# The first 20 gathers read raw rows of x, edge lists are built first, turns use four banks, and the staging copies go

## The chip, the cores and the metric

The kernel runs on one core of a Trainium2 chip. The metric is the device time of one launch in microseconds, the median of several runs; a profiled execution gives the trace. Engines: TensorE (PE, with its weight loads as PEld), VectorE (DVE), ScalarE (ACT), GpSimd (POOL), and SyncE (SP), which issues DMAs only.

## What is computed

x has 3125 rows of 256 float32. There are 50,000 edges, sorted by destination. `xn` is the layer norm of each row of x (mean and variance over 256, no scale or shift). Three branches follow:

- graph: `x_neigh[dst] += w_edge * xn[src]` over all edges, then `xn @ w_self.T + x_neigh @ w_neigh.T`, each row divided by its length;
- linear attention on xn with 8 heads: `K = elu(xn Wk) + 1`, `V = xn Wv`, the sums `K^T V` and `sum K` over all 3125 rows, then per row a query product, an output projection, a layer norm, a two-layer perceptron on `[xn, msg]`, a layer norm, and `xn +` that;
- `x2 = x + graph + attention`, then `x2 + experts(layernorm(x2))`, where each row goes through the 2 best of 6 three-layer experts.

```
xn = _layernorm(x)
x = x + gnn(xn, src, dst, edge_weight, w_self, w_neigh) + mix(xn, Wq, Wk, Wv, Wm, W1, W2, g1, b1, g2, b2)
x = x + ffn(_layernorm(x), router..., expert...)
```

## The kernel before, in words

Rows lie in 25 tiles of 125 (`NT`, `TR`), in 5 groups of 5 (`NG`, `TG`). The edges lie in 400 chunks of 125, four chunks make a "quad" (`QC`), so there are 100 quads. For a chunk, POOL issues one indirect DMA (L567) that fetches 128 rows of the stored `xn_rows` in DRAM, by the source numbers in `src_g`, into one of 20 places of a ring in SBUF (`msg`, 5 quads deep, `RQ`). DVE builds a one-hot matrix of 125 x 64, scaled by the edge weights (`build`, L1151). PE multiplies message rows by one-hot (`agg`, L668), and DVE adds the 64-column result to a window of `accT` (`quad`, L1171). A place of the ring comes free when PE has done its quad: POOL waits for `s_quad` before the gathers of the quad five later. One-hots are built 3 quads ahead (`AHEAD`).

The work falls into stages.

- **Start.** SP loads x into `resid` (10 DMAs). ACT's queue loads sources, destinations and weights, then the last layer's bias (`b3_raw`), and later stores one zero row, `x_rows<-arena`. DVE takes moments of the 25 tiles (L1081, L1085), their inverse roots by a bit trick and three Newton steps (`rsqrt`, L65 to L70), and writes `xn` (L1090): groups 0 and 1 to `rowA`, `rowB`, groups 2 to 4 to the ring itself. SP stores `xn` to DRAM (L483). PE turns each tile (L651) into one of two banks of `ps_row`, ACT copies it to `xnT` (L940). DVE adds xn of groups 2 to 4 into `resid` (`add_rows`, L1097: one instruction of 1280 columns per group), because the ring must be emptied. Then it prepares the edges: destinations less the lowest of their row (L1105 to L1112), small constants, and the turned lists `relT` and `wT` (L1134). The first destination of each quad goes through DRAM and back (`window_starts`, `low_row`: ACT, L945 to L948). POOL starts gathering when all of xn is stored, the three groups are added and all tiles are turned.
- **Key and value turns** (stage 0): a loop over 5 groups; a turn is one tile and one quad. PE computes key and value columns of a tile (L693), ACT takes exp, relu and a copy out of the bank (L962 to L964), DVE makes the key (L1195), PE multiplies key by value (L683) a turn later, and each turn also does one `agg`. PE reads the tile from `colA`, into which SP copies a group of `xnT` at a time (L488, 5 DMAs of 625 KB from SBUF to SBUF). Once a group DVE adds the bias of the last norm to `resid` (L1198, 1280 columns).
- **Mix** (opening, a loop of 4 passes, closing): the rest of the attention branch by an order written out by hand (`STEPS`), with 10, 4 x 15 and 5 quads between its steps.
- **Projection, router and lists, experts**: L813 onwards, after `s_phase`.

Of the kernel before, what the change touches and what calls it, by code (L numbers as in the profile page):

```python
# [27 lines left out]
ALU = mybir.AluOpType  # L28
# [4 lines left out]
LN_EPS = 1e-5  # L33
# [40 lines left out]
def gps_layer_kernel(nc, x, src, dst, edge_w, w_self_t, w_neigh_t, wq, wk, wv, wm, w1, w2, g1c, b1c, g2, b2,  # L74
# [67 lines left out]
    assert QPG0 == TG and QPG0 == RQ and NQ <= 128 and RH == 128  # L142
# [30 lines left out]
    with ctx:  # L173
# [169 lines left out]
        s_stage = sem("s_stage")  # L343
# [77 lines left out]
        xn_rows = [rowA[:, :, :], rowB[:, :, :]] + [msg[:, k * TG:(k + 1) * TG, :] for k in range(NG - 2)]  # L421
        assert RING >= (NG - 2) * TG
# [15 lines left out]
        b3_raw = colB[0:HD + NX, 0, 0:D]  # L438
# [35 lines left out]
        def _(sp):  # L474
# [42 lines left out]
        def _(pool):  # L517
# [28 lines left out]
            nc.gpsimd.tensor_copy(src_g[:, 0:RING], srcT[:, 0:RING]).then_inc(s_src, 1)  # L546
            for g in range(NG):
# [6 lines left out]
            with pool.Fori(0, NQ // RQ // 2) as b:  # L554
                for half in range(2):
                    pool.wait_ge(s_src, 2 * b + (half + 1))
                    for q in range(RQ):

                        hold(pool, "gpsimd", s_quad, 2 * RQ * b + (half * RQ + q + 1))
                        if q == RQ - 1:  # L560

                            other = (1 - half) * RING
                            nc.gpsimd.tensor_copy(src_g[:, other:other + RING],
                                                  srcT[:, bass.ds(2 * RING * b + (half + 1) * RING, RING)]
                                                  ).then_inc(s_src, 1)
                        for c in range(q * QC, (q + 1) * QC):
                            nc.gpsimd.indirect_dma_start(  # L567
                                out=msg_pad[:, c, :], out_offset=None, in_=xn_dram[:, :],
                                in_offset=bass.IndirectOffsetOnAxis(
                                    ap=src_g[:, half * RING + c:half * RING + c + 1], axis=0),  # L570
                            ).then_inc(s_msg[q], 16)
# [61 lines left out]
        def _(pe):  # L633
# [13 lines left out]
            for n in range(NT):  # L647
                pe.wait_ge(s_xn, n + 1)
                pe.wait_ge(s_xnT, 1 + max(n - 1, 0))
                for c in range(KC):  # L650
                    last = nc.tensor.transpose(ps_row[:, n % 2, c * TR:(c + 1) * TR],  # L651
                                               xn_rows[n // TG][:, n % TG, c * 128:(c + 1) * 128], ident[0:TR, 0:TR])
                last.then_inc(s_xn_tr, 1)
# [3 lines left out]
            turn_list(dst_f, ps_big[:, 0, :])  # L657

            def agg(first, qpg, g, q):

                place = q % RQ
# [3 lines left out]
                pe.wait_ge(s_msg[place], 16 * QC * (qpg // RQ) * g + 16 * QC * ((first + q) // RQ + 1))  # L665
                for k in range(KC):
# [10 lines left out]
            with pe.Fori(0, NG) as g:  # L677
                def key_value_product(t):
                    pe.wait_ge(s_key, 1 + TG * g + t + 1)
                    if t == 0:  # L680
                        pe.wait_ge(s_kvsum, 1 + g)
                    for c in range(KC):
                        last = nc.tensor.matmul(ps_row[:, c, 0:129], rowB[:, t, c * 128:(c + 1) * 128],  # L683
                                                v_g[:, t, c, :], start=(t == 0), stop=(t == TG - 1))
                    last.then_inc(s_kvp, 1)

                for t in range(TG):
                    if t == 0:
                        pe.wait_ge(s_xnT, 1 + TG * NG)
                        pe.wait_ge(s_stage, 16 * g + 16)  # L690
                    pe.wait_ge(s_kv_ev, 1 + TG * g + max(t - 1, 0))
                    for c in range(KC):
                        last = nc.tensor.matmul(ps_big[0:TR, t % 2, :], colA[:, c, t * TR:(t + 1) * TR],  # L693
                                                wkv_sb[:, c, :], start=(c == 0), stop=(c == KC - 1))
                    last.then_inc(s_kv_mm, 1)
                    if t:
                        key_value_product(t - 1)
                    agg(0, QPG0, g, t)
                key_value_product(TG - 1)
# [207 lines left out]
        def _(act):  # L907
# [24 lines left out]
            act.dma_start(x2_dram[0:1, :], accT[0:1, 0, 0:D]).then_inc(s_zero_out, 16)  # L932
            act.wait_ge(s_x[NG - 1], 16 * len(SPLIT))
# [4 lines left out]
            for n in range(NT):  # L938
                act.wait_ge(s_xn_tr, 1 + n + 1)
                nc.scalar.copy(xnT[:, :, n * TR:(n + 1) * TR], cols(ps_row[:, n % 2, 0:KC * TR])).then_inc(s_xnT, 1)  # L940


            act.wait_ge(s_edge_ready, 2)
# [603 lines left out]
```

## Time and profile before

| | |
|---|---|
| median of 3 runs | 932.58 us (929.84 to 932.89) |
| profiled execution | 928.89 us, its span 926.8 us |
| busy in the span | PE 797.8, POOL 590.6, DVE 486.0, ACT 226.9 us |
| mean granted TensorE clock | 0.909 |
| gathers (L567) | 400, 387.9 us busy |

The span is from the first to the last instruction; the difference to the execution's time lies around it. A row of a timeline has its start, its length, engine, line, operation, what it writes and reads, how many instructions were merged, and in brackets how long the engine was idle before and for whom. "issue" in that place is time in which the engine waited for nothing that the profile shows.

### The profile page before, as it was taken

The numbers are of one execution on the slowest core, as the hardware profiler recorded it, in microseconds if no ns is written. First come the engines' busy times: TensorE is split into PE (matmuls) and PEld (weight loads), VectorE is DVE, ScalarE is ACT, GpSimd is POOL, SyncE is SP. The second block draws the span as 40 slices with busy tenths as digits, with TensorE's granted clock in tenths as the row PEclk, the third lists the DMA queues.
The fourth block names the chain that finished last, engine by engine and source line by source line (L and its number), as shares of the span: only waits on it lengthen the run. The fifth ranks groups of instructions, "written<-read, shape, count | busy, mean of one in ns | idle before, by whom it ended". The sixth has DMA issues, their size and how long they took to land.

```text
span 926.8 us, 16182 instructions
## 1 busy us (share of the span) xinstructions
PE 797.8 (86%) x4706; PEld 671.0 (72%) x4706; DVE 486.0 (52%) x1640; ACT 226.9 (24%) x662; POOL 590.6 (64%) x604
## 2 busy tenths in 40 slices
PE   0669888887999999899799798999196999999996
PEld 0347565676699798689689777776195888888885
DVE  4845443445246555445456354996763555555552
ACT  1312211210322122122122211444001333333332
POOL 4177777777777777777777761701304677777764
PEclk9999999977899999799799799998556999999998
DMA  7774445333333333333333332353202444545543
GB/s 189 174 196 126 128 130 158 102 104 107 103 108 104 102 108 102 103 105 103 105 103 104 104 101 97 108 156 109 81 1 57 65 76 78 78 73 81 79 63 43
DMA packets 54898, 95.29 MB, mean 103 GB/s; under 512 B 10424, under 2 KB 38080, under 8 KB 54848
## 3 DMA queue, kind: packets, MB, share of 16 engines
q0 software_dynamic: 30720, 68.19, 31.2%
q1 hardware_dynamic: 20728, 22.95, 8.6%
q10 hardware_dynamic: 3400, 3.50, 1.2%
q8 instruction: 29, 0.48, 0.2%
q14 instruction: 21, 0.17, 0.1%
HBM read 73.94 MB, written 17.47 MB: 99 GB/s over the span
## 4 chain that ended last, share of the span: by engine, by line
PE 49%; POOL 25%; issue 12%; DVE 8%; DMA 3%; ACT 1%; POOLq 0%; SPq 0%; DVEq 0%; ACTq 0%
POOL ring L567 24%; PE ps_row L891 8%; PE ps_big L758 7%; PE ps_agg L668 7%; PE ps_agg L891 5%; PE ps_tr L891 3%; PE ps_big L869 3%; PE ps_row L887 2%; PE ps_row L813 2%; PE ps_row L767 2%; DMA resid<-in_x 1%; PE ps_big L725 1%; PE ps_att L869 1%; DMA ring<-xn_rows,src_g 1%; PE ps_row L850 1%
## 5 line engine op out<-in xcount | busy, mean ns | idle before, releaser
L567 POOL DMA_INDIRECT ring<-xn_rows,src_g x400 | 387.9, 970 | 150.5 <-issue 145.9
L668 PEld LDWEIGHTS ps_agg<-ring 125*128 125x128 f32 x1600 | 209.9, 208 | 57.3 <-issue 38.9
L668 PE MATMUL ps_agg<-ring 125*128 125x64 f32 x1600 | 212.4, 291 | 39.1 <-DMA ring<-xn_rows,src_g 35.2
L624 POOL DMA_INDIRECT out_rows<-cols,out_row x60 | 95.0, 1584 | 44.9 <-ACT cols L1063 40.6
L1151 DVE TENSOR_SCALAR ring<-win_iota,rel_g,w_g 125x64 f32<-125x64 f32 x412 | 103.7, 336 | 0.7
L610 POOL DMA_INDIRECT cols<-x_rows,gather_row x60 | 58.9, 981 | 60.6 <-DVE gather_row L1467 34.5
L891 PE MATMUL ps_row<-ew_hl,turned_hl 128*128 x540 | 85.4, 295 | 0.0
L891 PEld LDWEIGHTS ps_row<-ew_hl,turned_hl 128*128 128x128 f32 x540 | 70.3, 190 | 7.7
L1492 DVE TENSOR_TENSOR turned_hl<-ps_big,turned_hl 128x256 fp32r<-128x256 f32 x60 | 25.5, 425 | 78.1 <-ACT turned_hl L1055 78.0
L693 PE MATMUL ps_big<-mix_w,cols 128*125 128x512 f32 x100 | 53.7, 663 | 12.8 <-DMA cols<-arena 12.8
L1253 DVE BATCH_NORM_STATS2 st_g<-rows 125x6 f32<-125x256 f32 x50 | 21.3, 426 | 74.7 <-ACT rows L1006 45.1
L1063 ACT ACTIVATE cols<-ps_row,slot_gate 128x256 f32<-128x256 f32 x60 | 28.4, 474 | 128.2 <-PE ps_row L891 128.2
L1171 DVE TENSOR_TENSOR arena<-arena,ps_agg 128x128 f32 x100 | 28.4, 284 | 58.6 <-PE ps_agg L668 55.5
L597 POOL CAST ew_hl<-raw 128x512 fp32r<-128x512 f32 x18 | 11.3, 630 | 72.4 <-DMA raw<-in_ew 45.9
L758 PE MATMUL ps_big<-arena,mix_w 128*128 (+2 forms) x160 | 55.8, 475 | 1.1 <-ACT cols L992 1.1
L891 PE MATMUL ps_agg<-ew_hl,turned_hl 128*128 x360 | 52.0, 293 | 0.9 <-DVE turned_hl L1492 0.2
L1055 ACT ACTIVATE turned_hl<-ps_big 128x256 fp32r<-128x256 f32 x120 | 39.5, 381 | 49.8 <-PE ps_big L869 49.8
L758 PE MATMUL ps_big<-cols,mix_w 128*128 128x375 f32 (+1 forms) x160 | 49.9, 435 | 0.0
L891 PEld LDWEIGHTS ps_agg<-ew_hl,turned_hl 128*128 128x128 f32 x360 | 45.8, 190 | 5.1 <-issue 4.8
L1000 ACT ACTIVATE cols<-ps_big 128x375 f32<-128x375 f32 (+1 forms) x40 | 17.3, 432 | 130.8 <-PE ps_big L758 130.8
L767 PE MATMUL ps_row<-mix_w,cols 128*125 128x256 f32 x200 | 48.8, 391 | 0.0
L869 PE MATMUL ps_big<-ident,cols 128*128 128x128 f32 x240 | 38.7, 283 | 7.1 <-DMA cols<-x_rows,gather_row 5.5
(227 smaller groups left out, 1224.2 us busy)
## 6 DMA issues: line engine op xcount, KB each, us to landing
ring<-xn_rows,src_g POOLq DMA_INDIRECT x400, 2.8
raw<-in_ew SPq DMA_DIRECT2D x18, 256.0 KB, 2.7
cols<-arena SPq DMA_DIRECT2D x5, 625.0 KB, 4.3
resid<-in_x SPq DMA_DIRECT2D x5, 560.0 KB
x_rows<-rows SPq DMA_DIRECT2D x5, 560.0 KB
out_rows<-resid SPq DMA_DIRECT2D x5, 560.0 KB
xn_rows<-ring SPq DMA_DIRECT2D x3, 560.0 KB
cols<-in_eb SPq DMA_DIRECT2D x2, 768.0 KB, 7.3
```

The costliest lines, as they stand in the source:

```text
L567: nc.gpsimd.indirect_dma_start(out=msg_pad[:, c, :], out_offset=None, in_=xn_dram[:, :], in_offset=bass.IndirectOffsetOnAxis(ap=src_g[:, h ...
L610: nc.gpsimd.indirect_dma_start(out=picked[:, i % PICKED, :], out_offset=None, in_=x2_dram[:, :], in_offset=bass.IndirectOffsetOnAxis(ap=ga ...
L624: nc.gpsimd.indirect_dma_start(out=out[:, :], out_offset=bass.IndirectOffsetOnAxis(ap=out_row[:, j:j + 1], axis=0), in_=given[:, j % GIVEN ...
L668: last = nc.tensor.matmul(ps_agg[:, q % 2, k * WIN:(k + 1) * WIN], msg[:, place * QC + c, k * 128:(k + 1) * 128], onehot[:, place * QC + c ...
L693: last = nc.tensor.matmul(ps_big[0:TR, t % 2, :], colA[:, c, t * TR:(t + 1) * TR], wkv_sb[:, c, :], start=(c == 0), stop=(c == KC - 1))
L758: last = nc.tensor.matmul(ps_big[:, i % 2, 0:n * TR], w1_sb[:, c, m * 128:(m + 1) * 128], col, start=(c == 0), stop=(c == 2 * KC - 1))
L767: last = nc.tensor.matmul(ps_row[0:TR, i % 2, 0:D], hid[:, c, k * TR:(k + 1) * TR], w2_sb[:, c, :], start=(c == 0), stop=(c == H1 - 1))
L869: last = nc.tensor.transpose(TURNED_BANKS[u][:, c * SLOT:(c + 1) * SLOT], rows[:, c * 128:(c + 1) * 128], ident[:, :])
L891: last = nc.tensor.matmul(out_bank, turned_hl[:, u, j % 2, a, c, :], ew_sb[u][:, b, e, c, :].squeeze(1), start=(u < 2 and c == 0 and a + b ...
L1055: nc.scalar.activation(turned_hl[:, u, j % 2, 0, :, :].rearrange("p c n -> p (c n)"), TURNED_BANKS[u], ACT.Relu if u else ACT.Copy).then_i ...
L1063: nc.scalar.activation(given[:, j % GIVEN, :], LAYER_BANKS[2][0], ACT.Copy, scale=slot_gate[:, j:j + 1]).then_inc(s_y, 1)
L1151: last = nc.vector.tensor_scalar(onehot[:, place * QC + c, :], win_iota[:, :], rel_g[:, c0 + c:c0 + c + 1], w_g[:, c0 + c:c0 + c + 1], ALU ...
```

## The change

- POOL issues the first 20 gathers (5 quads) as soon as the source lists are there, from `x` itself and not from the stored `xn`. DVE takes the moments of the fetched rows (`moments`), chunks 0 to 11 after the tiles of x, chunks 12 to 19 in the first turn; ACT normalises them in place (`even_out`), before the turns and ahead of the third turn. PE waits for that (`s_even`). The ring no longer holds tiles of xn; groups 2 to 4 lie in `rowC` and two parts of `cols`.
- The next gathers wait, as before, for the stores of xn and for the ring's places.
- DVE prepares the edges first, before the moments of x; ACT copies `relT` and `wT` in DVE's place and sends the window starts early. The one-hots of the first three quads are built between the moments of groups 1 and 2.
- PE turns tiles over four banks instead of two, after the lists.
- The additions of xn to `resid` move behind: group 1 before the turns, the others one in each of the groups 0, 2, 3 and 4, ahead of the bias addition.
- PE reads key and value tiles from `xnT` itself; the five copies to `colA` go.
- The loop over 5 groups is written out on PE, ACT and DVE.

```diff
@@ sync
-            sp.wait_ge(s_xnT, 1 + TG * NG)
-            with sp.Fori(0, NG) as g:
-                sp.wait_ge(s_kv_mm, 1 + TG * g)
-                sp.dma_start(colA[:, :, :], xnT[:, :, bass.ds(g * GN, GN)]).then_inc(s_stage, 16)
@@ gpsimd
+            pool.wait_ge(s_src, 1)
+            for q in range(RQ):
+                for c in range(q * QC, (q + 1) * QC):
+                    nc.gpsimd.indirect_dma_start(
+                        out=msg_pad[:, c, :], out_offset=None, in_=x[:, :],
+                        in_offset=bass.IndirectOffsetOnAxis(ap=src_g[:, c:c + 1], axis=0)).then_inc(s_msg[q], 16)
             for g in range(NG):
                 pool.wait_ge(s_rows_out[g], 16 * len(SPLIT))
-            pool.wait_ge(s_v0b, NG - 2)
-            pool.wait_ge(s_xn_tr, 1 + NT)
+            gather(0, 1)
+            with pool.Fori(1, NQ // RQ // 2) as b:
...
@@ tensor
+                if qpg == 0 and first + q < RQ:
+                    pe.wait_ge(s_even, QC * (first + q + 1))
...
-                    if t == 0:
-                        pe.wait_ge(s_xnT, 1 + TG * NG)
-                        pe.wait_ge(s_stage, 16 * g + 16)
+                    if n == 0:
+                        pe.wait_ge(s_xnT, 1 + NT)
@@ scalar
+            act.wait_ge(s_edge_ready, 2)
+            for k in range(2):
+                act.dma_start(low_dram[k:k + 1, :].rearrange("k p -> p k"), low_i[:, k:k + 1],
+                             allow_slow_non_contiguous=True).then_inc(s_low_out, 16)
+            act.wait_ge(s_edge_tr, 3)
+            for t, bank in ((relT, ps_big[0:TR, 0, 0:NCH]), (wT, ps_att[0:TR, 0:NCH])):
+                nc.scalar.copy(t[:, 0:NCH].rearrange("p (q j) -> p j q", j=QC),
+                               bank.rearrange("p (j q) -> p j q", j=QC)).then_inc(s_relT, 1)
+            act.wait_ge(s_low_out, 32)
+            act.dma_start(low_row[:, :, :], low_dram.rearrange("(a k) n -> a k n", a=1)).then_inc(s_low_in, 16)
...
+            def even_out(part):
+                act.wait_ge(s_moments, part + 1)
+                for c in range(RAW_STATS[part][0] * QC, RAW_STATS[part][1] * QC):
+                    nc.scalar.activation(msg[:, c, :], msg[:, c, :], ACT.Identity, bias=shift_x[:, c:c + 1],
+                                         scale=rs_x[:, c:c + 1]).then_inc(s_even, 1)
             act.wait_ge(s_zero, 4)
+            even_out(0)
+            for g in range(NG):
                 for t in range(TG):
+                    if g == 0 and t == 2:
+                        even_out(1)
@@ vector
+            ln = Links(dve, s_v0)
+            for g in range(NG):
+                dve.wait_ge(s_x[g], 16 * len(SPLIT))
+                for t in range(TG):
+                    ln.add(nc.vector.bn_stats(st_all[:, g * TG + t, :], resid[:, g * TG + t, :]))
+                if g == 1:
+                    dve.wait_ge(s_relT, 2)
...
+                    for q in range(AHEAD):
+                        build(q, q * QC)
...
+            def moments(part):
+                lo, hi = (q * QC for q in RAW_STATS[part])
+                own = slice(lo, hi)
+                for c in range(lo, hi):
+                    if c % QC == 0:
+                        dve.wait_ge(s_msg[c // QC], 16 * QC)
+                    m.add(nc.vector.bn_stats(st_x[:, c, :], msg[:, c, :]))
+                m.wait()
+                for c in range(lo, hi):
+                    m.add(nc.vector.bn_aggr(mv_x[:, c, :], st_x[:, c, :]))
+                m.wait()
+                m.link(nc.vector.tensor_scalar(ve_x[:, own], mv_x[:, own, 1], LN_EPS, None, ALU.add))
+                rsqrt(nc, m, rs_x[:, own], ve_x[:, own], rt_x[:, own])
+                nc.vector.scalar_tensor_tensor(out=shift_x[:, own], in0=mv_x[:, own, 0], scalar=-1.0, in1=rs_x[:, own],
+                                               op0=ALU.mult, op1=ALU.mult).then_inc(s_moments, 1)
...
+            moments(0)
+            add_rows(1)
+            dve.wait_ge(s_v0b, 1)
+            for g in range(NG):
...
+                    if g == 0 and q == 0:
+                        moments(1)
+                if g != 1:
+                    add_rows(g)
```

## Rows read from the trace of the kernel before

**Rows 1.** the head of the profile page.

```profile
span 926.8 us, 16182 instructions
```

**Rows 2.** the waits of all engines: who waited, for what, us, times, longest.

```profile
POOL ring L567 <- issue: 145.9, 376, 31.8
...
PE ps_agg L668 <- DMA ring<-xn_rows,src_g: 35.2, 31, 2.9
```

**Rows 3.** the gather line alone: duration in ns (least/median/most), first and last start.

```profile
L567 POOL DMA_INDIRECT ring<-xn_rows,src_g x400: 942/946/3712, 42.8 to 552.8; - x134
```

**Rows 4.** timeline of POOL from 40 to 130 us: start, us, what, [idle before].

```profile
42.76 1.18 POOL L567 DMA_INDIRECT ring<-xn_rows,src_g  x1 [31.79 <-issue]
...
57.98 0.94 POOL L567 DMA_INDIRECT ring<-xn_rows,src_g  x1 [0.30 <-issue]
59.23 3.71 POOL L567 DMA_INDIRECT ring<-xn_rows,src_g  x1 [0.30 <-issue]
...
70.86 0.95 POOL L567 DMA_INDIRECT ring<-xn_rows,src_g  x1 [0.30 <-issue]
...
97.25 0.95 POOL L567 DMA_INDIRECT ring<-xn_rows,src_g  x1 [0.30 <-issue]
...
99.75 2.10 POOL L567 DMA_INDIRECT ring<-xn_rows,src_g  x1 [0.30 <-issue]
102.16 0.95 POOL L567 DMA_INDIRECT ring<-xn_rows,src_g  x1 [0.30 <-issue]
...
126.02 1.43 POOL L567 DMA_INDIRECT ring<-xn_rows,src_g  x1 [0.30 <-issue]
```

**Rows 5.** timeline of DVE from 0 to 110 us.

```profile
18.01 3.43 DVE L1081 BATCH_NORM_STATS2 st_all<-resid 125x6 f32<-125x256 f32 x10 [0.59 <-DMA resid<-in_x]
21.47 1.76 DVE L1085 BATCH_NORM_AGGREGATE mv_all<-st_all 125x2 f32<-125x6 f32 x25
...
25.90 3.32 DVE L1090 TENSOR_SCALAR rows<-resid,mv_all,rstd_all 125x256 f32<-125x256 f32 x10
29.14 4.92 DVE L1090 TENSOR_SCALAR ring<-resid,mv_all,rstd_all 125x256 f32<-125x256 f32 x15
...
38.31 0.41 DVE L1105 CAST cols<-cols 100x500 f32<-100x500 int32 x1
...
41.45 0.41 DVE L1124 TENSOR_TENSOR b_hl<-cols,b_hl 6x256 fp32r<-6x256 f32 x1
...
55.76 0.25 DVE L1180 TENSOR_REDUCE over_at<-low_row 1x1 f32<-1x100 int32 x1 [10.95 <-DMA low_row<-window_starts]
...
56.49 2.83 DVE L1151 TENSOR_SCALAR ring<-win_iota,rel_g,w_g 125x64 f32<-125x64 f32 x12
59.24 2.88 DVE L1097 TENSOR_TENSOR resid<-resid,rows 125x1280 f32<-125x1280 f32 x2
...
99.55 1.49 DVE L1198 TENSOR_TENSOR resid<-resid,b_bc 125x1280 f32 x1
```

**Rows 6.** timeline of ACT, start-up and first output tiles.

```profile
12.31 0.40 ACT L930 CAST b_hl<-cols 6x256 fp32r<-6x256 f32 x1 [2.70 <-DMA cols<-in_eb]
...
28.29 0.78 ACT L940 COPY arena<-ps_row 128x250 f32<-128x250 f32 x2 [0.42 <-PE ps_row L651]
...
56.60 0.38 ACT L962 ACTIVATE el_e<-ps_big 125x256 f32<-125x256 f32 x1 [14.75 <-PE ps_big L693]
...
231.39 0.80 ACT L992 ACTIVATE cols<-ps_tr,b_sb,g_sb 128x125 f32<-128x125 f32 x2 [9.71 <-PE ps_tr L714]
```

**Rows 7.** timeline of PE, the first turns and the last wait.

```profile
57.83 3.67 PE L668 MATMUL ps_agg<-ring 125*128 125x64 f32 x16 [1.85 <-DVE ring L1151]
61.30 3.72 PE L693 MATMUL ps_big<-mix_w,cols 128*125 128x512 f32 x4
...
65.34 1.90 PE L668 MATMUL ps_agg<-ring 125*128 125x64 f32 x16
...
530.16 3.65 PE L668 MATMUL ps_agg<-ring 125*128 125x64 f32 x16 [1.43 <-DMA ring<-xn_rows,src_g]
```

More of the change, by code:

```diff
@@ L547, in _ @@
             for g in range(NG):
                 pool.wait_ge(s_rows_out[g], 16 * len(SPLIT))
-            pool.wait_ge(s_v0b, NG - 2)
-            pool.wait_ge(s_xn_tr, 1 + NT)
-            with pool.Fori(0, NQ // RQ // 2) as b:
-                for half in range(2):
[L556 to L571, printed above, removed]
@@ new lines, in gather @@
+            def gather(b, half):
+                pool.wait_ge(s_src, 2 * b + (half + 1))
+                for q in range(RQ):
+                    hold(pool, "gpsimd", s_quad, 2 * RQ * b + (half * RQ + q + 1))
+                    if q == RQ - 1:
+                        other = (1 - half) * RING
+                        nc.gpsimd.tensor_copy(src_g[:, other:other + RING],
+                                              srcT[:, bass.ds(2 * RING * b + (half + 1) * RING, RING)]
+                                              ).then_inc(s_src, 1)
+                    for c in range(q * QC, (q + 1) * QC):
+                        nc.gpsimd.indirect_dma_start(
+                            out=msg_pad[:, c, :], out_offset=None, in_=xn_dram[:, :],
+                            in_offset=bass.IndirectOffsetOnAxis(
+                                ap=src_g[:, half * RING + c:half * RING + c + 1], axis=0),
+                        ).then_inc(s_msg[q], 16)
@@ L574, in _ @@
+            gather(0, 1)
+            with pool.Fori(1, NQ // RQ // 2) as b:
+                for half in range(2):
+                    gather(b, half)
             pool.wait_ge(s_src, 1 + NQ // RQ)
@@ L657, in _ @@
             turn_list(dst_f, ps_big[:, 0, :])
+            for n in range(NT):
+                pe.wait_ge(s_xn, n + 1)
+                if n >= len(X_BANKS):
+                    pe.wait_ge(s_xnT, 1 + n - len(X_BANKS) + 1)
+                for c in range(KC):
+                    last = nc.tensor.transpose(X_BANKS[n % len(X_BANKS)][:, c * TR:(c + 1) * TR],
+                                               xn_rows[n // TG][:, n % TG, c * 128:(c + 1) * 128], ident[0:TR, 0:TR])
+                last.then_inc(s_xn_tr, 1)
             def agg(first, qpg, g, q):
-                place = q % RQ
+                place = (first + q) % RQ
                 pe.wait_ge(s_hot, g * qpg + (first + q + 1))
@@ new lines, in _ @@
+            for n in range(NT):
+                if n == 0:
+                    ln.wait()
+                ln.add(nc.vector.bn_aggr(mv_all[:, n, :], st_all[:, n, :]))
+            ln.wait()
+            ln.link(nc.vector.tensor_scalar(ve_all[:, :], mv_all[:, :, 1], LN_EPS, None, ALU.add))
+            rsqrt(nc, ln, rstd_all[:, :], ve_all[:, :], rtmp_all[:, :])
+            for n in range(NT):
+                nc.vector.tensor_scalar(xn_rows[n // TG][:, n % TG, :], resid[:, n, :], mv_all[:, n, 0:1],
+                                        rstd_all[:, n:n + 1], ALU.subtract, ALU.mult).then_inc(s_xn, 1)
@@ new lines, in _, with add_rows @@
+            nc.vector.memset(zr[:, :, :], 0.0).then_inc(s_lists, 1)
+            def add_rows(*groups):
+                for g in groups:
+                    dve.wait_ge(s_xn, NT)
+                    nc.vector.tensor_tensor(out=resid[:, g * TG:(g + 1) * TG, :], in0=resid[:, g * TG:(g + 1) * TG, :],
+                                            in1=xn_rows[g], op=ALU.add).then_inc(s_v0b, 1)
+            m = Links(dve, s_raw)
+            def moments(part):
[13 more added lines that the diff above has]
+                                               op0=ALU.mult, op1=ALU.mult).then_inc(s_moments, 1)
@@ L1159, in quad @@
                     dve.wait_ge(s_quad, g * qpg + (first + q + AHEAD + 1))
-                    build((q + AHEAD) % RQ, q * QC)
+                    build((first + q + AHEAD) % RQ, q * QC)
                 if not q:
```

112 lines of the change are left out of this document (41 added, 71 removed).

## The prediction

> **What bounds the kernel now.** I first compared the span, 926.8 us [rows 1], with the gather line: 400 indirect DMAs, the first at 42.8, the last at 552.8 us [rows 3]. That is 510 us for 399 spacings, 1.278 us each. Single spacings are 1.25 to 1.26 (57.98 to 59.23 [rows 4]), so POOL goes from one gather to the next for more than half of the span. Then the waits: POOL's 145.9 us of idle time ahead of gathers is "issue", 0.3 us before nearly every one plus the first 31.8, not a wait for a ring place; PE waits 31 times for a gathered chunk, 35.2 us in all [rows 2]. PE last waits so at 530.16 [rows 7], and everything after that hangs on it. So one number decides the middle of the kernel: when the gather stream starts and what holds it up. PE is close behind as second bound. After the stream nothing is edited; I take what follows at its old length.
>
> Two more things are to be seen. First, the stream starts at 42.76 after an idle time of 31.79 us, so POOL has nothing to do from 10.97 on [rows 4]. Second, three gathers are long: 3.71 us at 59.23 beside two DVE additions of 1280 columns (59.24, 2.88 us), 2.10 at 99.75 beside one of them (99.55, 1.49 us) and 1.43 at 126.02 in the next group [rows 4, 5]. Against the usual 0.946 [rows 3] that is a stall of 2.77, 1.15 and 0.48 us.
>
> **The change part by part.** All times are on the profiled execution's clock. I follow the chain to the start of gather 40 (counted from 0), which is at 97.25 now [rows 4].
>
> *First 20 gathers.* They start near 11.3, as soon as POOL is idle now, and need 20 x 1.25 = 25 us, to 36.3. Gather 20 still needs its ring place, so PE must have done quad 0. POOL idles again until then; that idle time hides a slow start of the first 20.
>
> *Edges first on DVE.* The weights are landed by 12.31 at the latest, when ACT has the bias that was loaded behind them [rows 6]; I take 11.5. The same steps take 41.45 - 38.31 = 3.1, the two small steps with the bias 0.8 more [rows 5]: 15.4. The step then waits for the store of the zero row, issued near 12.5, which nobody waited for before: 16. Bounds are 14.5 and, by the only small store whose round trip is shown (window starts and their reload, over 10.95 us of DVE's idle time), 22 [rows 5]. Moments of 10 tiles 3.4, two copies and 12 one-hots 3.4, moments of 15 tiles 5.1 [rows 5]: 28. The loads of x now share the DMA engines with gathers and with the store of window starts; DVE saw the last two groups from 18.01 on [rows 5]. Their delay costs nothing until about 26 and beyond that counts in full; between 0 and 6 I take 1.5: 29.5. Aggregates and roots are 25.90 - 21.44 = 4.4, the 25 normalisations 8.2 [rows 5]: 42.1. Today they end at 34.1, so **xn is 8 us later**.
>
> *Turning over four banks.* Before, two tiles took about 1.2 us by turns of PE and ACT (ACT's copies 0.78, idle 0.42 before) [rows 6]. Free of that, ACT's 0.4 a tile limits: 25 tiles end near 45. The first key and value product follows (3.7 at PE's slow pace, below) and is done before quad 0 can start. Worth nothing by itself, since the next step is later. The `colA` copies likewise: PE waited for gathers anyway from 98 on. The shared lists' copies on ACT and the loop written out are hidden in the same way, below what the stream tolerates (a ring of 5 quads).
>
> *Moments of the gathered rows.* DVE after 42.1: 0.6 for the memset and the spill maximum, then 12 x 0.344 + 12 x 0.07 + 12 chained small steps like those between 23.2 and 25.9 (2.6) + 0.2 = 7.8 [rows 5]: 50.5. ACT then normalises 12 chunks. Nearest are 0.38 for 256 columns out of PSUM and 0.80 for two of 125 columns with scale and bias from memory [rows 6]; the ends are 0.38 and 0.80 a chunk, and I take 0.45, near the first, since columns and not the fixed part should grow: 5.4, to 55.9, the first four at 52.3. PE does quad 0: 3.67, as now after an idle time, or 1.90 [rows 7]: **place 0 is free at 56.1**, gathers 20 to 23 run to 61.2.
>
> *Second half.* ACT's three outputs for tile 0: 56.9, DVE's key 0.4: 57.3. Then `moments(1)`: 8 x 0.344 + 8 x 0.07 + 2.8 = 6.1: 63.4, one-hots, addition and second key 2.0: 65.5. PE's product of key and value 0.7, then quad 2 1.9: **68.1**. The stream by itself would want that place at 56.1 + 2 x 5.06 = 66.2, so it waits 2 us here. ACT's eight further chunks (3.6, to 67.0) let quads 3 and 4 end near 72.5 and 76.5, before the stream asks (73.2 and 78.3). Gather 40 starts at 68.1 + 3 x 5.06 + 0.2 = 83.5, and with the two DVE additions now standing at the end of group 0 (2.77, as at 59.23) at **86.3: 10.9 us earlier than 97.25**.
>
> *Additions inside the stream.* Before, three of the five additions of xn were made before the stream and the other two in its first 20. Now those of groups 2, 3 and 4 stand beside the bias additions in later groups. Each lengthens a hold on POOL by its own 1.49. Bounds: 0 (if it falls into POOL's own pauses) and 2.5 (2.97 in place of 0.48) each. I take 1.49 x 3 = 4.5.
>
> The trace shows such an addition holding a gather three times over. The Trainium skill (SBUF — State Buffer, "Who interferes with whom") names the contended thing, a port pair that VectorE and GpSimd share, but infers that `tensor_tensor` does not hold up descriptor generation, while `tensor_scalar` can. By that both stall terms would be nothing. The trace differs on both halves: beside 12 one-hots of `tensor_scalar` (56.49 to 59.32) the gather at 57.98 takes its usual 0.94 [rows 4, 5].
>
> **Sum.** Gain 10.9 - 4.5 = 6.4 us. PE follows: at the end of stage 0 it waits for each quad, so it goes into the mix in the same state, and its last wait moves by as much. The profiled execution would go from 928.9 to 922.5; its time is 3.7 below the median of 932.58, so the median goes to **926.1**.
>
> **The rivals.**
>
> *A. The additions cost POOL nothing more.* For it: the last three stalls shrink to 0.48 as the phase locks; by the skill's inference it would be so too. Against: 3.71 for two additions in a row. The gain is then 6.4 + 4.5 + up to 2.8 = 11 to 13.7: about **920**.
>
> *B. The head start is lost before it arrives.* The x loads, the zero row's store or the slow small store share the engines with early gathers; DVE gets to xn late. Against: POOL's 18 us of slack, and DVE's stall points are near the end of the loads anyway. Each microsecond beyond 29.5 counts in full. With the zero row at the upper bound (6 later, of which the x wait of 1.5 is absorbed) the gain is 6.4 - 4.5 = 2: **931**. The time stays within 0.3% (2.8 us, about what this kernel's measurement can tell).
>
> *C. PE stays slow through the first turns: slower.* Now quad 0 takes 3.67 and the next product 3.72, and only from 65.34 on quads take 1.90, the higher of the two clock levels [rows 7]. The new first turns are full of short pauses of PE. If it stays at the lower level, a turn is 3.7 + 1.2 + 3.7 = 8.6 instead of 4.5. Quad 2 ends at 70.5, 3 at 79.1, 4 at 87.7; gather 36 waits for the last, gather 40 starts at 87.7 + 5.1 + 2.8 = 95.6, and after the 4.5 of later stalls the kernel is 2.8 slower: **935**, and 3.5 more for each further turn at that level. It decides from the fourth slow turn on. Against: in the present trace two slow stretches sufficed.
>
> *D. The gathers come early and PE can't use it.* PE is nearly as full as POOL in the mix. It waits for chunks in each pass, though, as late as 530.16, so there is room. If it failed, the time would be that of B.
>
> **How the numbers follow.** Forecast 0.45, A 0.20, B and D together 0.20, C 0.15. The forecast's own range is 922 to 929. From 919 (A with an ACT step of 0.38) to 934 (C at its threshold) holds 8 of 10. Faster by over 0.3%: the forecast but for its upper edge, A and a part of B: 0.71. Within: 0.19, mostly B. Slower: 0.10, most of C and a late B.
>
> **What would show it.** In the new trace: gather 0 near 11, gather 20 near 56 after an idle time of some 20 us, a second pause of about 2 us ahead of gather 28, gather 40 near 86; gathers of 3.7 us at the end of groups 0, 2, 3 and 4; DVE's last xn tile near 42, `moments(0)` 7.8 us long; the last gather near 546. If that one starts at 541 with no long gathers it was A; if gather 20 comes after 61, B; if quads 1 to 4 take 3.7 us, C; if the last gather is early and the span isn't, D. I am wrong in principle if POOL waits for ring places in the mix.

## The result, and the profile after

The changed kernel takes **923.5 us** (median of 6 runs, 922.6 to 925.3), the kernel before on the same chip 930.8 us (6 runs, 928.9 to 932.9). The ratio is 0.992, with a 95% interval of 0.991 to 0.994: **7.3 us faster**, where 6.4 were forecast. The profiled executions are 922.77 and 928.89 us.

The head of the page and the two waits that answer to [rows 1, 2]; POOL has a new releaser, the ring place (PE's quad), with 24.0 us in one piece:

```profile
span 920.5 us, 16046 instructions
```

```profile
POOL ring L576 <- issue: 107.4, 353, 0.3
...
PE ps_agg L685 <- DMA ring<-xn_rows,src_g: 28.6, 21, 2.8
POOL ring L576 <- PE ps_agg L685: 27.7, 9, 24.0
```

The gathers by group (busy us, mean ns | idle before); they are to be set against 387.9 us for 400 before:

```profile
L576 POOL DMA_INDIRECT ring<-xn_rows,src_g x380 | 365.5, 962 | 138.0 <-issue 107.4 <-PE ps_agg L685 27.7 <-POOL src_g L572 2.9
...
L558 POOL DMA_INDIRECT ring<-in_x,src_g x20 | 19.5, 974 | 6.0 <-issue 5.8 <-POOL src_g L554 0.2
```

POOL's timeline after the change. Gather 0 is the first row, gather 20 the one at 60.53, 24 at 66.05, 28 at 71.82, 40 at 87.36, the last one at 543.49:

```profile
11.29 1.22 POOL L558 DMA_INDIRECT ring<-in_x,src_g  x1 [0.17 <-POOL src_g L554]
...
60.53 0.95 POOL L576 DMA_INDIRECT ring<-xn_rows,src_g  x1 [23.97 <-PE ps_agg L685]
...
66.05 0.95 POOL L576 DMA_INDIRECT ring<-xn_rows,src_g  x1 [0.82 <-PE ps_agg L685]
...
71.82 0.95 POOL L576 DMA_INDIRECT ring<-xn_rows,src_g  x1 [1.07 <-PE ps_agg L685]
...
78.08 0.95 POOL L576 DMA_INDIRECT ring<-xn_rows,src_g  x1 [0.30 <-issue]
79.33 1.09 POOL L576 DMA_INDIRECT ring<-xn_rows,src_g  x1 [0.30 <-issue]
80.73 1.22 POOL L576 DMA_INDIRECT ring<-xn_rows,src_g  x1 [0.30 <-issue]
...
87.36 0.95 POOL L576 DMA_INDIRECT ring<-xn_rows,src_g  x1 [0.30 <-issue]
...
543.49 0.95 POOL L576 DMA_INDIRECT ring<-xn_rows,src_g  x1 [0.30 <-issue]
```

DVE after the change: the wait for the zero row, the moments of the last 15 tiles, the normalisation, the first step of `moments(0)`, and the two additions at the end of group 0:

```profile
18.91 0.07 DVE L1135 MEMSET relT<- 125x12 f32 x1 [2.91 <-DMA x_rows<-arena]
...
25.15 4.99 DVE L1155 BATCH_NORM_STATS2 st_all<-resid 125x6 f32<-125x256 f32 x15
...
34.83 5.11 DVE L1170 TENSOR_SCALAR rows<-resid,mv_all,rstd_all 125x256 f32<-125x256 f32 x15
39.86 3.31 DVE L1170 TENSOR_SCALAR cols<-resid,mv_all,rstd_all 125x256 f32<-125x256 f32 x10
...
43.45 4.00 DVE L1191 BATCH_NORM_STATS2 table_f<-ring 125x6 f32<-125x256 f32 x12
...
78.10 1.51 DVE L1179 TENSOR_TENSOR resid<-resid,rows 125x1280 f32<-125x1280 f32 x1
79.64 1.49 DVE L1248 TENSOR_TENSOR resid<-resid,b_bc 125x1280 f32<-125x1280 f32 x1
```

ACT after the change, with its queue (ACTq, where it issues DMAs): six weight loads stand directly ahead of the first normalisation of gathered rows.

```profile
50.63 0.40 ACTq L974 DMA_DIRECT2D mix_w<-in_wq  x1
51.06 0.49 ACTq L974 DMA_DIRECT2D mix_w<-in_wm  x1
51.58 1.04 ACTq L974 DMA_DIRECT2D mix_w<-in_w  x2
52.65 0.53 ACTq L974 DMA_DIRECT2D g_sb<-in_g1c  x1
53.20 0.45 ACTq L974 DMA_DIRECT2D b_sb<-in_b1c  x1
53.76 6.00 ACT L981 ACTIVATE ring<-ring,sv 125x256 f32<-125x256 f32 x12 [9.67 <-issue]
```

PE's first turns, and its last wait for a gathered chunk:

```profile
55.98 3.65 PE L685 MATMUL ps_agg<-ring 125*128 125x64 f32 x16 [9.68 <-ACT ring L981]
59.42 3.67 PE L710 MATMUL ps_big<-mix_w,arena 128*125 128x512 f32 x4
...
63.37 1.90 PE L685 MATMUL ps_agg<-ring 125*128 125x64 f32 x16
...
68.58 0.71 PE L699 MATMUL ps_row<-values,rows 125*128 125x129 f32 x4 [1.55 <-DVE rows L1240]
69.13 1.90 PE L685 MATMUL ps_agg<-ring 125*128 125x64 f32 x16
...
520.81 3.65 PE L685 MATMUL ps_agg<-ring 125*128 125x64 f32 x16 [1.44 <-DMA ring<-xn_rows,src_g]
```

So the account of time is short. Gather 40 starts 9.9 us earlier than before [rows 4], the last gather 9.3 earlier [rows 3], PE's last wait 9.35 earlier [rows 7]. From there to the end nothing is edited, and yet the span is only 6.3 shorter: the stretch from the projection's first matmul to the end is 354.2 us before and 357.1 after. In the profiles of the ten kernels below it lies between 353.4 and 357.4: 354.8 to 357.4 in the four that ran on one chip, 353.4 to 354.7 in the six on two others. The whole of this difference arises in the projection, the router and the lists: from the projection's first matmul to the first counting product (`counts`) it is 92.0 us before, 95.2 after and 91.3 to 95.4 in the ten, and from there to the end 261.2 to 262.4 in all twelve. No edit touches that part; what makes it longer or shorter wasn't tested. Each kernel has one profile, so a difference of up to 4 us between two profiled spans can lie there, and the comparisons below go by the gathers.

### The profile page after: what moved, and what is told of

Its sections match the earlier page's. It is cut to its first block, busy times and chain, and to the rows that moved or that the text cites. A ratio compares the mean times of both kernels' runs of the same rounds, so it can differ in the third digit from the quotient of the medians.

```text
span 920.5 us, 16046 instructions
## 1 busy us (share of the span) xinstructions
PE 791.6 (86%) x4706; PEld 670.2 (73%) x4706; DVE 492.2 (53%) x1704; ACT 236.5 (26%) x684; POOL 587.4 (64%) x604
## 4 chain that ended last, share of the span: by engine, by line
PE 44%; POOL 26%; issue 13%; DVE 9%; DMA 4%; ACT 1%; ACTq 1%; POOLq 0%; SPq 0%; DVEq 0%
POOL ring L576 26%; PE ps_row L909 8%; PE ps_big L776 5%; PE ps_agg L909 5%; PE ps_agg L685 5%; PE ps_tr L909 3%; PE ps_row L831 3%; PE ps_big L887 3%; PE ps_row L905 2%; PE ps_att L887 1%; PE ps_row L868 1%; PE ps_agg L868 1%; PE ps_row L785 1%; PE ps_big L852 1%; DMA cols<-in_eb 1%
## 5 line engine op out<-in xcount | busy, mean ns | idle before, releaser
L576 POOL DMA_INDIRECT ring<-xn_rows,src_g x380 | 365.5, 962 | 138.0 <-issue 107.4
L710 PE MATMUL ps_big<-mix_w,arena 128*125 128x512 f32 x100 | 51.5, 639 | 0.7 <-ACT arena L968 0.7
L776 PE MATMUL ps_big<-cols,mix_w 128*128 128x375 f32 (+1 forms) x160 | 52.0, 449 | 0.0
```

What stands on the lines that cost most here:

```text
L576: nc.gpsimd.indirect_dma_start(out=msg_pad[:, c, :], out_offset=None, in_=xn_dram[:, :], in_offset=bass.IndirectOffsetOnAxis(ap=src_g[:, h ...
L710: last = nc.tensor.matmul(ps_big[0:TR, t % 2, :], xnT[:, c, n * TR:(n + 1) * TR], wkv_sb[:, c, :], start=(c == 0), stop=(c == KC - 1))
L776: last = nc.tensor.matmul(ps_big[:, i % 2, 0:n * TR], w1_sb[:, c, m * 128:(m + 1) * 128], col, start=(c == 0), stop=(c == 2 * KC - 1))
```

## The experiments

Each ratio is to the kernel before on the same chip; the change itself stands at 0.992.

**ScalarE's weight loads moved behind.** The wait for all stores of xn and the six loads go from ahead of the normalisations into the second group of turns.

```diff
-            act.wait_ge(s_rows_out[NG - 1], 16 * len(SPLIT))
-            for t, w in ((wq_sb, chunked(wq)), ... (b1_sb, b1c)):
-                act.dma_start(...).then_inc(s_wmix, 16)
             even_out(0)
+            act.wait_ge(s_rows_out[1], 16 * len(SPLIT))
             for g in range(NG):
                 for t in range(TG):
+                    if g == 1 and t == 0:
+                        ... (the wait and the six loads)
```

> The change, but ScalarE issues the six weight loads of the mix in the second group of turns and not ahead of its first normalisation; before the turns it waits only for the store of group 1 of xn, whose rows the keys overwrite. Theory (the chain to ring place 0 ends in ScalarE's 12 normalisations, which start at 53.76 us although their factors are there at 51.0, since ScalarE issues six loads from 50.63 to 53.65): they start at 51.0, gather 20 at 57.8 (60.53 with the change), gather 28 near 69.1 (71.82), gather 40 near 84.6 (87.36), and the time falls by 2.7 us to about 920.8, ratio to before 0.989. Rival (the second half, quads 1 and 2, is held by the moments of the other 8 chunks or by PE's slow start whatever ScalarE does first): gather 20 is earlier, gather 28 and 40 are not, the time stays at 923.5.

Measured 920.7 us, ratio 0.990 (0.989 to 0.992). ACT and POOL of this kernel; the idle time of ACT is now put down to DVE, which ends the moments:

```profile
51.13 6.00 ACT L977 ACTIVATE ring<-ring,sv 125x256 f32<-125x256 f32 x12 [6.63 <-DVE sv L1200]
```

```profile
57.90 0.95 POOL L576 DMA_INDIRECT ring<-xn_rows,src_g  x1 [21.36 <-PE ps_agg L685]
...
96.00 2.25 POOL L576 DMA_INDIRECT ring<-xn_rows,src_g  x1 [0.30 <-issue]
```

Gather 20 comes 2.63 us earlier, gather 40 at 84.73 the same 2.63. So the loads, and the wait for the last store of xn ahead of them, were what held the first turn. The time is 2.8 us below the change's by the medians and 1.7 by the ratios, whose intervals just overlap. The last gather is only 1.1 earlier, at 542.38: the second row shows one place where time went back, a gather that began 0.05 us after the start of a bias addition (95.95, 1.48 us) and so was held 1.3 us; the gather at the same place of the change loses 0.14. What a shift brings depends on where additions then fall.

**No head start.** All 400 gathers read the stored xn, after its stores; the moments and normalisations of gathered rows go. Edges first, four banks and the rest stay.

```diff
+            for g in range(NG):
+                pool.wait_ge(s_rows_out[g], 16 * len(SPLIT))
...
-                        out=msg_pad[:, c, :], out_offset=None, in_=x[:, :],
+                        out=msg_pad[:, c, :], out_offset=None, in_=xn_dram[:, :],
...
-            even_out(0)
-            moments(0)
...  (and even_out(1), moments(1), PE's waits for s_even)
```

> The change without its head start: the first 20 gathers fetch rows of the stored xn once all of it is stored; no moments and no normalisation of gathered rows. All else (lists first, four banks, no staging copies, additions inside the turns, loop written out) stays. Theory (the start of the gather stream sets the time one for one): gather 0 at about 50.7 us, when the stores have landed, gather 40 at about 101.5, 14 us later than with the change and 4 later than before; time about 937, 6 slower than before (930.8). Rival (PE is the bound in the mix, and the stream's start is absorbed): gather 40 as late, but the last gather and the time within 2 us of before, 929 to 932.

Measured 934.2 us, ratio 1.005 (1.003 to 1.007): 4.5 us slower than before. The first gather of this kernel:

```profile
48.62 1.18 POOL L560 DMA_INDIRECT ring<-xn_rows,src_g  x1 [37.50 <-DMA xn_rows<-cols]
```

Gather 40 is at 99.69, 12.3 later than with the head start, and the time is 10.7 later (11.8, if each is set against the kernel before on its own chip). The change is therefore a head start worth 11 to 12 us and a later xn that costs 4 to 5, and here the stream's start goes into the time nearly one for one. Shifts of 3 to 4 us, below, don't show so clearly in the time.

**Is an addition's stall in the semaphore between the two?** In the change DVE waits on a semaphore between the addition of xn and that of the bias, since both write the same rows. Here the bias goes to another group's rows, so that nothing separates them.

```diff
-                dve.wait_ge(s_v0b, 1 + (g if g else 1))
-                ...resid[:, bass.ds(g * TG, TG), :]...
+                o = (1, 0, 3, 4, 2)[g]
+                dve.wait_ge(s_v0b, (1, 2, 2, 2, 3)[g])
+                ...resid[:, bass.ds(o * TG, TG), :]...
```

> The change, but in each group the bias addition goes to another group's rows than the xn addition ahead of it, so that VectorE doesn't wait between the two. Same work. Theory (a gather waits for the end of a VectorE addition it meets, and slips in between two only because VectorE pauses there for a semaphore): a gather beside each pair takes 3.7 us, as at 59.23 in the kernel before, instead of two of 1.1 to 1.5; four pairs cost 2.77 x 4 = 11.1 us of stall instead of 2.6, the last gather comes 8.5 later than 543.5 and the time is near 932. Rival (the stall depends on where a gather stands when the addition starts, not on the pause): stalls stay at 0.4 to 0.8 a pair, the time stays at 923.5.

Measured 921.8 us, ratio 0.991 (0.989 to 0.993). POOL of this kernel, beside additions that start at 79.84 (1.48 us) and 81.25 (1.49):

```profile
80.02 2.13 POOL L576 DMA_INDIRECT ring<-xn_rows,src_g  x1 [0.30 <-issue]
82.45 1.10 POOL L576 DMA_INDIRECT ring<-xn_rows,src_g  x1 [0.31 <-issue]
```

The first gather ends while the second addition runs, although the additions follow without a wait. The theory of the missing pause falls: a gather is held by the addition that it meets, to 0.81 us after its end (79.84 + 1.48 + 0.83 = 82.15), not by both.

**No additions of xn.** Four of the five `add_rows` are left out, so that the output lacks four groups of xn.

```diff
-                if g != 1:
-                    add_rows(g)
-                dve.wait_ge(s_v0b, 1 + (g if g else 1))
```

> The change without the four additions of xn to the residual that it has inside the turns (groups 0, 2, 3 and 4; this work is left out); the bias additions stay. By the forecast's pricing these additions cost 4.5 + 1.5 to 2.8 us of the stream: time 916.5 to 917.5. By the trace of the change (long gathers sum to 2.6 us in those groups, part of it beside the bias additions that stay): at most 1.5 us, time 922 to 923.5.

Measured 922.3 us, ratio 0.991 (0.989 to 0.993), against 0.992 with them. The gather group of this kernel:

```profile
L576 POOL DMA_INDIRECT ring<-xn_rows,src_g x380 | 365.0, 961 | 138.6 <-issue 105.0 <-PE ps_agg L685 30.8 <-POOL src_g L572 2.9
```

365.0 us against 365.5, and gather 100 at 165.02 against 164.88. The additions for which 7.3 us were set down cost the stream less than 1. In the time the two kernels can't be told apart.

**The additions two by two,** groups 0 and 2 at the end of group 0, groups 3 and 4 at the end of group 3, to make the pair of the kernel before inside the stream.

```diff
-                if g != 1:
-                    add_rows(g)
-                dve.wait_ge(s_v0b, 1 + (g if g else 1))
+                if g == 0:
+                    add_rows(0, 2)
+                elif g == 3:
+                    add_rows(3, 4)
+                dve.wait_ge(s_v0b, (2, 1, 3, 4, 5)[g])
```

> The change with the four additions of xn inside the turns made in two adjacent pairs: groups 0 and 2 at the end of the first group of turns, 3 and 4 at the end of the fourth. Theory 1 (two additions of xn back to back, as at 59.24 us before, keep a gather out for both, since both take both operands whole from SBUF, while the bias addition lets it in): one gather of 3.5 to 3.7 us in each place. Theory 2 (it is a matter of where the gather stands when the first addition starts): gathers there of 1.1 to 2.3 us, none of 3.5. The time is within 0.3% of 923.5 by 2, and up to 4 us more by 1.

Measured 923.4 us, ratio 0.993 (0.991 to 0.995). POOL beside three additions of 1.48 us without a gap from 81.49 on:

```profile
81.66 2.13 POOL L576 DMA_INDIRECT ring<-xn_rows,src_g  x1 [0.30 <-issue]
84.10 1.10 POOL L576 DMA_INDIRECT ring<-xn_rows,src_g  x1 [0.30 <-issue]
```

Again one addition, not two, holds the gather. Even so gather 40 is at 91.02, 3.7 later than in the change, and the last gather at 547.70, 4.2 later. The additions are the smaller part of this: after an idle time of 1.44 us PE's quad 2 took 2.71 us and the product behind it 3.72, and again 2.89 and 3.72 at 86.30. The time is as with the change within the interval; in this profile the stretch behind the stream is 2.8 us shorter than in the change's. Then was the pair at 59.24 [rows 5] the cause of the 3.71 there at all?

**The kernel before without that pair.** The last two additions before its stream are left out, so that the output lacks groups 0 and 1 of xn.

```diff
-            add_rows(0, 1)
-            dve.wait_ge(s_v0b, NG)
+            dve.wait_ge(s_v0b, NG - 2)
```

> The kernel before, without its two additions of xn to groups 0 and 1 of the residual, which stood at 59.24 us beside the gather of 3.71 us (this work is left out). Theory 1 (the additions held that gather): the 14th gather takes 0.95 us, and everything after it is 2.8 us earlier until the first bias addition. Theory 2 (the transfers held it: the weights of the mix and the staging copy fill the DMA engines from 54 to 62 us, and a gather can't be handed over while earlier ones are stuck): the 14th gather, or one next to it, still takes 2 us or more.

Measured 923.8 us in one run, against a median of 929.7 for the kernel before. POOL of this kernel at the same place:

```profile
58.91 0.95 POOL L567 DMA_INDIRECT ring<-xn_rows,src_g  x1 [0.30 <-issue]
60.16 0.95 POOL L567 DMA_INDIRECT ring<-xn_rows,src_g  x1 [0.30 <-issue]
...
93.07 0.95 POOL L567 DMA_INDIRECT ring<-xn_rows,src_g  x1 [0.30 <-issue]
```

No long gather is left there, and gather 40 is at 93.07, 4.2 earlier than before. Of this 2.8 us are the gather at 59.23, 0.4 an earlier start of the stream and 1.1 the next hold, beside a bias addition (a gather of 2.19 us at 78.38 before, two of 0.95 and 1.09 here). So the pair did hold that gather. Why both held it there and only one at a time here is open. What differs in the rows is where the gather stands: it began 0.01 us before the first addition there, 0.17 and 0.18 after it in the two kernels above. But in the change one began 0.02 before the first addition and was not held at all (78.08), nor was one that began 0.01 before it with both edits below (74.18, 0.95 us). A hold over two additions was seen once, in one trace.

**Two banks in place of four** for the turning of tiles.

```diff
-        X_BANKS = (ps_row[:, 0, :], ps_row[:, 1, :], ps_tr, ps_agg[:, 0, :])
+        X_BANKS = (ps_row[:, 0, :], ps_row[:, 1, :])
```

> The change with two banks again for turning the tiles of x (the two of ps_row). Theory (turning isn't on the path; quad 0 waits for the normalised rows until 55.98 us): the tiles are all turned near 50.5 instead of 43.7 us, the first key and value product follows before 54, gather 20 and the time stay, within 0.3% of 923.5. Rival (turning matters, since ScalarE copies the tiles ahead of its normalisations and PE's first product then runs into quad 0): gather 20 is 1 to 3 us later than 60.5 and the time rises as much.

Measured 923.8 us, ratio 0.994 (0.992 to 0.995), the change's 0.992 within it. Turning ends at 51.0 in place of 44.1, and gather 20 comes 0.6 later, at 61.14. But gather 28 is 2.6, gather 40 3.9 and the last one 3.7 later, of which the time shows 0.3 us by the medians and 1.5 by the ratios. PE of this kernel, and its windows from 70 to 78 us (after the engines' busy times the granted clock, the DMA share, GB/s):

```profile
69.25 1.06 PE L699 MATMUL ps_row<-values,rows 125*128 125x129 f32 x4 [2.04 <-DVE rows L1240]
70.11 3.52 PE L685 MATMUL ps_agg<-ring 125*128 125x64 f32 x16
73.41 3.36 PE L710 MATMUL ps_big<-mix_w,arena 128*125 128x512 f32 x4
```

```profile
70.00:78.00 8.00, 8.00 (x35) 6.19 (x35) 2.02 (x9) 3.48 (x10) 3.73 (x4) 0.61 0.22 66
```

After an idle time of 2.04 us PE is back at the lower level, 1.2 GHz, for one quad and one product. That is rival C's mechanism, for one turn: 3.52 - 1.90 + 3.36 - 1.93 = 3.05 us. Another 1.0 of the 3.9 is a hold at 82.24 (2.13 us). That the two banks did it is not shown: three kernels of this series with four banks drop at the same quad, after shorter pauses. Idle times of 1.16 (the joined additions), 1.27 (the early moments, below) and 1.44 us (the pairs) were followed by quads of 2.22, 2.45 and 2.71 and by products of 3.33, 3.10 and 3.72, while 1.55 in the change and 1.34 with the late weight loads were followed by 1.90. So the length of the pause doesn't tell whether the level falls. PE of the kernel with early moments:

```profile
66.50 0.71 PE L699 MATMUL ps_row<-values,rows 125*128 125x129 f32 x4 [1.27 <-DVE rows L1242]
67.05 2.45 PE L685 MATMUL ps_agg<-ring 125*128 125x64 f32 x16
```

**Moments of x's first group early.** DVE takes them before it waits for the edge weights, and the wait for the zero row goes behind the normalisation of x.

```diff
+            dve.wait_ge(s_x[0], 16 * len(SPLIT))
+            for t in range(TG):
+                ln.add(nc.vector.bn_stats(st_all[:, t, :], resid[:, t, :]))
...
-            dve.wait_ge(s_zero_out, 16)
...
-            for g in range(NG):
+            for g in range(1, NG):
...  (the wait for s_zero_out follows after xn)
```

> The change, but VectorE takes the moments of group 0 of x before it waits for the edge weights (group 0 was there at 7.5 us in the kernel before; VectorE is idle until 11.97 with the change), and waits for the store of the zero row only after all of xn, not ahead of the moments (2.91 us idle with the change). Theory (the chain of VectorE up to xn sets the stream one for one): xn is done 1.7 + 2.9 = 4.6 us earlier, near 38.5; gather 20 near 56, gather 40 near 82.8, time near 919, ratio to before 0.987. Rival (the loads of x, slowed by the first gathers and by the store of window starts, are the next thing late): VectorE waits for the last groups of x and gains 1 to 2.5 us only, time 921 to 922.5.

Measured 919.9 us, ratio 0.992 (0.989 to 0.994). xn is done 2.3 us earlier and gather 20 at 58.46, 2.1 earlier; DVE now waits 2.35 us for x, as the rival had it. Gather 40 is only 0.4 earlier (the slower quad 2 above, and a gather of 2.14 us at 77.85), the last one 1.1. The ratio is that of the change: by itself this edit gives nothing that the time shows.

**Both edits together,** the late weight loads and the early moments.

> Both edits: VectorE's moments of group 0 first and no wait for the zero row's store ahead of the moments, and ScalarE's six weight loads moved behind. Theory (both lie on one chain and add up): gather 20 near 53.3 (60.53 with the change), gather 40 near 80, time near 916.5, ratio to before 0.985. Rival (they share one slack, or the stores of xn, which gather 20 also waits for, become the last): gather 20 not before 55, time 918.5 to 921.

Measured **916.4 us, ratio 0.987 (0.985 to 0.989)**. DVE and POOL of this kernel:

```profile
27.12 1.74 DVE L1158 BATCH_NORM_STATS2 st_all<-resid 125x6 f32<-125x256 f32 x5 [3.22 <-DMA resid<-in_x]
```

```profile
56.62 0.94 POOL L576 DMA_INDIRECT ring<-xn_rows,src_g  x1 [20.08 <-PE ps_agg L685]
```

Gather 20 comes at 56.62, not 53.3, 3.9 earlier than in the change: what was saved in front was partly spent in waiting for the last group of x, 3.22 us (the next experiment shows that the early gathers delay it). This version beats both kernels, the change by 0.5%.

**x loads first.** As the last, and POOL waits for all of x before its first gather.

```diff
+            pool.wait_ge(s_x[NG - 1], 16 * len(SPLIT))
```

> The version with both edits (moments of group 0 first, ScalarE's weight loads behind), and POOL's first gather waits until all of x is loaded. Theory (the first 20 gathers have 21 us of slack and slow the loads of x, for which VectorE waits 3.2 us until 27.1 in the version with both edits): first gather near 19.7, 20th near 44, VectorE no longer waits for x, gather 20 near 53.4 instead of 56.6, gather 40 near 80.3, time near 913.3, ratio to before 0.983. Rival (the store of window starts, not the gathers, slows the loads, or the stores of xn and the place of the ring now come together): gather 20 not before 55.5, time 915 to 917.

Measured 917.1 us, ratio 0.987 (0.984 to 0.990). POOL's first gather and gathers 20 and 28, and PE ahead of the latter:

```profile
20.37 1.18 POOL L559 DMA_INDIRECT ring<-in_x,src_g  x1 [9.26 <-DMA resid<-in_x]
...
53.43 0.94 POOL L577 DMA_INDIRECT ring<-xn_rows,src_g  x1 [7.90 <-PE ps_agg L686]
...
66.80 0.94 POOL L577 DMA_INDIRECT ring<-xn_rows,src_g  x1 [3.68 <-PE ps_agg L686]
```

```profile
61.47 1.23 PE L700 MATMUL ps_row<-values,rows 125*128 125x129 f32 x4 [2.14 <-DVE rows L1245]
62.49 3.51 PE L686 MATMUL ps_agg<-ring 125*128 125x64 f32 x16
65.80 3.15 PE L711 MATMUL ps_big<-mix_w,arena 128*125 128x512 f32 x4
```

The early gathers did delay x: without them x is there at 20.4, DVE doesn't wait, and gather 20 comes at 53.43, another 3.2 earlier. But quad 2 meets PE at the lower level after an idle time of 2.14: gather 28 is only 1.1 earlier. The rest goes at an addition (a gather of 2.13 us at 74.41, where it is 1.09 with both edits), and gather 40 is at 83.48, as with both edits. In the time nothing is gained.

## Why the prediction was right, and where only by luck

**The mechanism was right.** POOL's stream sets the time, its start moves PE's last wait, xn goes 8 us back and the head start outweighs it. The kernel without the head start shows both halves. From gather 28 on POOL never waits more than 0.30 us for a ring place, in the mix neither, and PE's last wait moves with the gathers, so rival D's mechanism didn't come.

**DVE's chain** came out within 1.1 us up to xn and 0.6 at its end (`moments(0)` done at 51.07, 50.5 set): edges at 11.97 (11.5), the zero row at 18.91 (16, an overrun of 2.9 within the bound of 22), the moments of x done at 30.14 (28 + 1.5), xn at 43.17 (42.1), `moments(0)` 7.6 long (7.8). The x wait of 1.5 did not occur, because the zero row's wait of 2.9 stood in front and hid it; the early moments brought it out (2.35, 3.22).

**The step that failed in the chain to gather 40** is "ACT then normalises 12 chunks" right behind the moments: ScalarE's queue was not read. Six weight loads that were behind all the turning stood between, from 50.63 to 53.65, and ACT started 2.7 us after the moments. Moving them gave 2.63 back. The chunk was 0.50 in place of 0.45: PE started quad 0 2.2 us after ACT's start and not 1.8. And a step was missing between the end of quad 0 and the gather that takes its place: it is 0.90 us (55.98 + 3.65 to 60.53), 0.90 or 0.91 in each of the eight other kernels with a head start, where 0.1 was set. DVE's 0.57, ACT's 2.69, the chunks' 0.42 and this 0.77 make up the 4.4 us between 56.1 and 60.5. Quad 0 itself took 3.65 (3.67 set), after 9.68 us of idle time and at a granted clock of 0.50 from 50 to 60 us, the lower level (in the kernel before the record of the clock shows 1.00 from 50 to 66 us over the same 3.67 and 3.72, so there it doesn't go with the durations); the product behind it 3.67, and quads 1 and 2 then 1.90. The pause of 2 us forecast ahead of gather 28 came in two parts, 0.5 us ahead of gather 24 and 0.8 ahead of 28, and for another reason in part: quad 1 came behind the late quad 0.

**The term that was mis-sized the other way** is "additions inside the stream": 2.77 for the pair of group 0 and 4.5 for groups 2 to 4, 7.3 us. Without the additions the gathers took 0.5 us less, and the ratio was 0.991 in place of 0.992, within the intervals. So rival A's mechanism held; its 920 wasn't reached, since the 4.4 us ahead of gather 20 stood against it. The reason is seen at 79.33 and 80.73: a gather can end while the next addition runs, and each is held only to 0.81 us after the end of the one that it meets. I had priced a pair by its one row, and the others by their own length. I had also read three long gathers in the trace of the kernel before where there are six in its seven additions inside the stream: 2.19 us at 78.38, 1.44 at 151.62 and 1.43 at 177.22 stand beside bias additions too. Together they were held 6.6 us beyond 0.95; with nine additions inside the stream the change's gathers are held 2.7.

The page "SBUF — State Buffer" of the Trainium skill ("Who interferes with whom") infers that `tensor_tensor` does not hold up descriptor generation. The trace disagrees: without the pair the 3.71 us gather of the kernel before is a plain one of 0.95, and gathers of 2.13 and 2.25 stand beside single additions. Only the four further additions together cost almost as little as if that inference held. On its other half the forecast read the page too strongly: it says that `tensor_scalar` can contend, not that each one does, and the gathers of 0.94 beside one-hots leave that open.

**So the two errors met:** gather 40 was forecast at 86.3 and came at 87.36; from there to the last gather it took 456.1 us, 455.6 before, where 4.5 more had been set. The gain at the last gather was 9.3, not 6.4, and 3 us of it are missing in the profiled span, in the unedited part. That the measured 7.3 lies so near the 6.4 is therefore luck in part: a chain 4.4 us too short, nearly 7 us of stalls that didn't come, and 3 us of which the forecast knew nothing. The forecast of 926.1 also stood on the median of 932.58; in the runs beside the change the kernel before had 930.83.

**"Worth nothing by itself"** for the four banks holds for the stream's first place (0.6 us), and for the time within the interval. With two banks quad 2 fell to the lower level, and gather 40 came 3.9 later. Whether the banks are the cause is open, since the level fell with four banks too.

**Rival C** did not come in the change (quad 2 takes 1.90), but its mechanism came in five neighbours of it, for one turn or a part of one, and with the pairs for two. Against 1.90 and 1.93 the quad and the product behind it cost 1.7 to 3.1 us more each time, where a slow turn had been priced at 3.5; it never lasted four turns. That the change itself was spared is a matter of small shifts that nothing in the forecast decided.

## What to carry to other kernels

When a step is made to wait for a new consumer's turn on an engine, read everything that stands in that engine's program between, DMA issues and their waits first: they cost little until they stand ahead of the critical instruction. A stall seen once beside an operation is the price of one alignment, not of the operation; take its rate from all places where the two meet, or leave both ends in the range. A gain at the front can be given back where the next wait grows: each of three steps forward here (2.6, 2.1 and 3.2 us) stood at the last gather as 1.1, 1.1 and 1.5, and the last two by themselves weren't to be seen in the time.

## What was not expected of the hardware

- A DMA issue on ScalarE's queue holds that engine: the six here took 0.40 to 0.53 us each and 3.0 in all. Others on the same queue took from 0.22 (28.37) to 1.97 us (29.08, `mix_w<-in_wv`).
- A normalisation with scale and bias from memory, SBUF to SBUF, 125 x 256 float32, takes 0.50 us on ACT in a row of 12.
- In the twelve traces a gather that began 0.04 us or more after the start of a 1280-column float32 addition on DVE ended 0.81 to 0.84 us after the end of that addition: gathers of 1.09 to 2.27 us. One that began 0.02 us or less after the start, or before it, was not held by that addition; where no earlier one held it either, it took 0.94 to 1.20 us. The one of 3.71 [rows 4] is the only exception: it began 0.01 before the first of its pair and ended 0.82 after the second.
- Ahead of quad 2 PE's product had idle times of 0.78 to 2.14 us. Quads of 1.90 us followed on 0.78, 0.92, 1.34 and 1.55, slower ones on 1.16 (2.22), 1.27 (2.45), 1.44 (2.71), 2.04 (3.52) and 2.14 (3.51). The granted clock of the stretch with 2.04 was 0.61, with 1.44 it was 0.51 from 70 to 76 us.
